# First two pairs of each gate/up chunk in another order, and half of the layer norm beside them

## The diff under test

Pair 0 of each chunk: its block products run in the order b11, b21, t2, t1, t3, b22, t4 (before: b11, b21, t1, t2, b22, t3, t4), with the casts, splits, copies and sums of ScalarE and DVE in an order to match; the copy of b11's product comes before the rest's copy and silu. Pair 1: the cast and split of its b11 come before the signs of the rest, and its first product with silu and its t4 are made before its section. The normalisation of half 1 of y (tokens 512 to 1023 of a chunk) of the chunk before, on DVE and ScalarE, moves from between pair 0 and the rest into the sections of pairs 1 and 2, and its stores behind the loads of pairs 2 to 5. In every section the split of b21 moves one pair ahead. inner8 is laid out tile by tile (tile, half, token instead of half, tile, token), with the rest as tile 0. GpSimd spreads its first two groups in exchanged order. On ScalarE, DVE and SyncE some sections leave the loop.

```diff
 W_OPS = ("b11", "t1", "t2", "b22", "t3", "b21", "t4")
 X_OPS = ("a11", "s1", "s2", "s4", "s3", "a12", "a22")
-FIRST_OPS = ("b11", "b21", "t1", "t2", "b22", "t3", "t4")
-X_ORDER = ("a11", "a12", "s3", "a22", "s1", "s2", "s4")
+FIRST_OPS = ("b11", "b21", "t2", "t1", "t3", "b22", "t4")
+X_ORDER = ("a11", "a12", "s3", "a22", "s2", "s1", "s4")
...
+FIRST_COPIES = (1, 0, 3, 2)
+FIRST_SUMS = (0, 2, 1, 3)
...
-        sb(gate_up, "inner8", [P, 2, ICH, HT], I8)
+        sb(gate_up, "inner8", [P, ICH, 2, HT], I8)
...
     def copy_count(chunk, n, step):
+        if isinstance(n, int) and n == 0:
+            return chunk * COPY_SEQ + 1 + FIRST_COPIES.index(step)
         return chunk * COPY_SEQ + 1 + n * COPIES + step
     def sum_count(chunk, n, step):
+        if isinstance(n, int) and n == 0:
+            step = FIRST_SUMS[step]
         return chunk * SUM_SEQ + 2 + n * SUM_STEPS + step
...
+    def packed(half, tiles):
+        return inner8[:, tiles.start + 1:tiles.stop + 1, half, :]
...
-            loop(sp, 0, (PAIRS - 3) // 2, load_two, peel=0)
+            beside_stores = 2 if chunk > 0 else 0
+            for i in range(beside_stores):
+                load_two(i)
+            if chunk > 0:
+                store_half(chunk - 1, 1)
+            loop(sp, beside_stores, (PAIRS - 3) // 2 - beside_stores, load_two, peel=0)
...
-                for name in ("s3", "s1"):
+                for name in ("s3", "s2"):
                     load_x_op(chunk + 1, name)
                 sp.wait_ge(piece_done[0], (chunk + 1) * KT)
-                for name in ("a22", "s2"):
+                for name in ("a22", "s1"):
                     load_x_op(chunk + 1, name)
                 sp.wait_ge(piece_done[1], (chunk + 1) * KT)
                 load_x_op(chunk + 1, "s4")
-            for half in range(2):
-                for n in range(HK):
-                    t, by_act = half * HK + n, n // 2
-                    sp.wait_ge(normed[by_act], chunk * HK + 2 * half + n % 2 + 1)
-                    row = chunk * FCH + t * P
-                    sp.dma_start(out[row:row + P, :], y[half][:, n, :]).then_inc(y_stored[2 if half else by_act], 16)
-                if half == 0 and not last:
-                    sp.wait_ge(y_stored[0], 16 * 2 * (chunk + 1))
-                    load_pair(1, 1)
+            store_half(chunk, 0)
+            if last:
+                store_half(chunk, 1)
+            else:
+                sp.wait_ge(y_stored[0], 16 * 2 * (chunk + 1))
+                load_pair(1, 1)
...
+            spread(chunk, 1, slice(2, 10))
+            pool.wait_ge(multiplied, product_count(chunk, n_last, "t2"))
             spread(chunk, 0, slice(8, 16))
-            pool.wait_ge(multiplied, product_count(chunk, n_last, "t2"))
-            spread(chunk, 1, slice(2, 10))
...
-            act.wait_ge(summed, sum_count(chunk, n, 0))
+            if not (isinstance(n, int) and n == 0):
+                act.wait_ge(summed, sum_count(chunk, n, 0))
+            elif chunk > 0:
+                act.wait_ge(summed, chunk * SUM_SEQ)
             nc.scalar.copy(first_sum, product_ps(par)["b11"]).then_inc(copied, 1)
         def copy_second(chunk, p):
             n, par, h = p
             act.wait_ge(multiplied, product_count(chunk, n, "t1"))
-            if isinstance(n, int) and n == 0:
-                act.wait_ge(silu_ready, place(chunk, 0) * 2)
-            else:
+            if not (isinstance(n, int) and n == 0):
                 act.wait_ge(product, place(chunk, n))
             nc.scalar.copy(both_up[:, 1, :], product_ps(par)["t1"]).then_inc(copied, 1)
...
             n, par, h = p
             act.wait_ge(multiplied, product_count(chunk, n, "t2"))
+            if isinstance(n, int) and n == 0:
+                act.wait_ge(silu_ready, place(chunk, 0) * 2)
             nc.scalar.copy(both_up[:, 0, :], product_ps(par)["t2"]).then_inc(copied, 1)
...
-        def section(chunk, p, rows, after):
-            copy_first(chunk, p)
-            take_signs(place(chunk, p[0]), rows)
-            copy_second(chunk, p)
+        def section(chunk, p, rows, after, opened=False):
+            if opened:
+                copy_second(chunk, p)
+                take_signs(place(chunk, p[0]), rows)
+            else:
+                copy_first(chunk, p)
+                take_signs(place(chunk, p[0]), rows)
+                copy_second(chunk, p)
...
+            cast_x(chunk, "a22", range(HK))
+            cast_x(chunk, "s2", range(HK))
+            copy_first(chunk, first(0))
+            cast_w(chunk, first(0), "t2")
             copy_rest(chunk)
-            cast_x(chunk, "a22", range(HK))
             cast_w(chunk, first(0), "t1")
-            cast_x(chunk, "s1", range(HK))
             if chunk == 0:
                 take_turned(per_u - 1, 1)
-            cast_w(chunk, first(0), "t2")
-            cast_x(chunk, "s2", range(HK))
+            cast_x(chunk, "s1", range(HK))
+            cast_x(chunk, "s4", range(HK))
             rest_silu(chunk)
-            copy_first(chunk, first(0))
+            cast_w(chunk, first(0), "t3")
+            rest_up(chunk)
+            copy_sum(chunk, first(0))
             cast_w(chunk, first(0), "b22")
             copy_second(chunk, first(0))
-            cast_x(chunk, "s4", range(HK))
-            copy_sum(chunk, first(0))
-            for name in ("t3", "t4"):
-                cast_w(chunk, first(0), name)
-            if chunk > 0:
-                take_root(act, chunk - 1, 1)
-                norm_rows(act, chunk - 1, 1)
-            else:
+            cast_w(chunk, first(0), "t4")
+            cast_w(chunk, first(1), "b11")
+            if chunk == 0:
                 act.wait_ge(biased[1], per_u)
             take_signs(place(chunk, 0), REST)
-            for name in ("b11", "t1", "t2", "b22", "t3", "b21"):
+            for name in ("t1", "t2", "b22"):
                 cast_w(chunk, first(1), name)
             silu_first(chunk, first(0))
             silu_second(chunk, first(0))
-            cast_w(chunk, first(1), "t4")
+            copy_first(chunk, first(1))
+            for name in ("t3", "b21", "t4"):
+                cast_w(chunk, first(1), name)
             def two(i):
                 for more in range(2):
                     p = in_loop(i, more)
                     after = (p[0] + 1, 1 - p[1], p[2] + 1 if p[1] else p[2])
                     section(chunk, p, P, after)
-            loop(act, 0, n_last // 2 - 1, two, peel=0)
+            section(chunk, first(1), P, first(2), opened=True)
+            if chunk > 0:
+                take_root(act, chunk - 1, 1)
+            section(chunk, first(2), P, first(3))
+            if chunk > 0:
+                norm_rows(act, chunk - 1, 1)
+            loop(act, 1, n_last // 2 - 2, two, peel=0)
             section(chunk, first(n_last - 1), P, first(n_last))
...
-            dve.wait_ge(copied, chunk * COPY_SEQ + 1)
+            dve.wait_ge(copied, chunk * COPY_SEQ + 2)
             dve.wait_ge(rest_multiplied, 3 * chunk + 3)
...
+            if stored:
+                dve.wait_ge(half_turned, 2 * stored)
...
         def inner8_tile(n):
-            return inner8[:, :, bass.ds(n, 1), :].rearrange("p h a t -> p h (a t)")
-        def section(chunk, p, before, after):
-            make_t(chunk, p, "t4")
-            multiply_pair(chunk, before)
-            split_w(chunk, p, "b21")
+            return inner8[:, bass.ds(n + 1, 1), :, :].rearrange("p a h t -> p h (a t)")
+        def section(chunk, p, before, after, opened=False):
+            if not opened:
+                make_t(chunk, p, "t4")
+                multiply_pair(chunk, before)
             split_w(chunk, p, "t4")
...
                 split_w(chunk, after, "t3")
+                split_w(chunk, after, "b21")
...
+            split_w(chunk, first(0), "t2")
+            split_x(chunk, "s2", range(HK))
             split_w(chunk, first(0), "t1")
             split_x(chunk, "s1", range(HK))
-            split_w(chunk, first(0), "t2")
+            split_x(chunk, "s4", range(HK))
             sum_rest(chunk)
-            split_x(chunk, "s2", range(HK))
             make_t(chunk, first(0), "t3")
+            split_w(chunk, first(0), "t3")
             split_w(chunk, first(0), "b22")
-            split_x(chunk, "s4", range(HK))
-            split_w(chunk, first(0), "t3")
             make_t(chunk, first(0), "t4")
+            multiply_rest(chunk)
             split_w(chunk, first(0), "t4")
-            sum_first_up(chunk, first(0))
-            sum_second_up(chunk, first(0))
-            if chunk > 0:
-                finish_half(dve, chunk - 1, 1)
-            multiply_rest(chunk)
+            split_w(chunk, first(1), "b11")
             make_t(chunk, first(1), "t1")
             make_t(chunk, first(1), "t2")
-            split_w(chunk, first(1), "b11")
+            sum_second_up(chunk, first(0))
             split_w(chunk, first(1), "t1")
             split_w(chunk, first(1), "t2")
```

(58 more changed lines are left out.)

## The program it belongs to

```python
xf = x / 128.0
gate = einsum('bsh,ih->bsi', xf, w_gate)        # 2752 x 1024 weights
up = einsum('bsh,ih->bsi', xf, w_up)
inter_q = trunc(clip(silu(gate) * up * 128.0, -128.0, 127.0)).astype(int8)
down = einsum('bsi,hi->bsh', inter_q.astype(float32), w_down)
out = trunc(clip(down * 128.0, -128.0, 127.0)).astype(int8)
x = layernorm(x + out)
```

## Baseline

| | |
|---|---|
| median of 3 runs | 2022.28 us (2021.46 to 2024.93) |
| profiled execution, own time | 2019.73 us |
| its span | 2017.9 us |
| TensorE matmul busy | 1955.0 us, 97% of the span |
| DVE busy | 1357.1 us, 67% |
| ScalarE busy | 975.8 us, 48% |
| GpSimd busy | 160.8 us, 8% |
| granted TensorE clock, mean | 0.992 |

### Profiler output for the unedited kernel

How to read it: one execution, slowest core, us unless ns; L and a number is a source line. 1 busy time by engine, 2 the same in 40 slices (tenths; PEclk the granted TensorE clock), 3 DMA queues, 4 the chain that set the end, 5 groups by cost and what they waited for, 6 DMA issues and landing times.

```text
span 2017.9 us, 29082 instructions
## 1 busy us (share of the span) xinstructions
PE 1955.0 (97%) x10376; PEld 1591.7 (79%) x10376; DVE 1357.1 (67%) x1879; ACT 975.8 (48%) x1278; POOL 160.8 (8%) x92
## 2 busy tenths in 40 slices
PE   8999999999998999899999999999799999999997
PEld 6878888788877778778888888888688888888885
DVE  3234676576677876787777777566877777776446
ACT  4235565566666752544444445223744444445222
POOL 0001211111113322000000002000000000002000
PEclk9999999999999999999999999999999999999998
DMA  6459469669678459311111113654411111114222
GB/s 203 142 185 259 132 179 232 190 180 234 187 204 220 156 164 295 115 63 42 62 42 61 62 42 94 222 162 158 149 60 62 43 61 62 42 42 159 75 73 90
DMA packets 211151, 262.61 MB, mean 130 GB/s; under 512 B 107792, under 2 KB 165264, under 8 KB 207120
## 3 DMA queue, kind: packets, MB, share of 16 engines
q1 hardware_dynamic: 211088, 261.77, 42.8%
HBM read 198.82 MB, written 62.91 MB: 130 GB/s over the span
## 4 chain that ended last, share of the span: by engine, by line
PE 82%; DVE 6%; SPq 4%; DMA 4%; issue 2%; ACT 2%; ACTq 0%; DVEq 0%; POOL 0%
PE bank L2077 40%; PE tile_ps L860 23%; PE bank L2118 16%; PE bank L1163 1%; DMA w_raw<-in_w_qkv 1%; DMA x1t_scratch<-x_tok 1%; SPq L412 1%; PE pv_ps L883 1%; DMA v_in<-qkv_scratch 1%; PE scores_ps L872 1%; SPq L385 1%; DVE v_diag L736 1%; SPq L1183 1%; SPq L402 1%; DVE x_lo L721 1%
## 5 line engine op out<-in xcount | busy, mean ns | idle before, releaser
L860 PE MATMUL tile_ps<-x_hi,w_hi 128*128 128x512 f32 x768 | 302.5, 394 | 9.7 <-DVE x_lo L721 9.5
L860 PE MATMUL tile_ps<-x_lo,w_hi 128*128 128x512 f32 x768 | 299.5, 390 | 0.0
L860 PE MATMUL tile_ps<-x_hi,w_lo 128*128 128x512 f32 x768 | 299.4, 390 | 0.0
L726 DVE TENSOR_TENSOR w_lo<-w_raw,w_hi 128x1024 fp32r<-128x1024 f32 x96 | 126.0, 1312 | 232.3 <-ACT w_hi L584 231.2
L2118 PE MATMUL bank<-inner,down_hi 128*128 128x512 f32 x704 | 226.8, 394 | 1.4 <-DVE down_lo L1675 1.4
L2118 PE MATMUL bank<-inner,down_lo 128*128 128x512 f32 x672 | 215.3, 391 | 0.0
L2077 PE MATMUL bank<-s_hi,t_hi 128*128 128x512 f32 x504 | 199.8, 396 | 7.2 <-issue 3.7
L2077 PE MATMUL bank<-s_hi,t_lo 128*128 128x512 f32 x504 | 198.2, 393 | 0.0
L2077 PE MATMUL bank<-s_lo,t_hi 128*128 128x512 f32 x504 | 196.7, 390 | 0.0
L860 PEld LDWEIGHTS tile_ps<-x_hi,w_hi 128*128 128x128 f32 x768 | 144.5, 188 | 44.7 <-DVE w_lo L726 7.9
L860 PEld LDWEIGHTS tile_ps<-x_hi,w_lo 128*128 128x128 f32 x768 | 144.4, 188 | 30.5
(11 more groups left out here) (175 smaller groups left out, 3722.8 us busy)
## 6 DMA issues: line engine op xcount, KB each, us to landing
w_raw<-in_w_qkv SPq DMA_DIRECT2D x96, 512.0 KB, 4.0
pair_raw<-in_w_gu SPq DMA_DIRECT2D x84, 512.0 KB, 4.3
qkv_scratch<-stage SPq DMA_DIRECT2D x96, 256.0 KB, 3.0
down_raw<-in_w_d SPq DMA_DIRECT2D x32, 704.0 KB, 4.2
q_in<-qkv_scratch SPq DMA_DIRECT2D x32, 256.0 KB, 6.8
k_in<-qkv_scratch SPq DMA_DIRECT2D x32, 256.0 KB, 9.7
v_in<-qkv_scratch SPq DMA_DIRECT2D x32, 256.0 KB, 12.4
o_scratch<-o_out SPq DMA_DIRECT2D x16, 512.0 KB, 7.4
```

What stands on the lines that cost most here:

```text
L726: nc.vector.tensor_tensor(w_lo[s][:], w_raw[s][:], w_hi[s][:].bitcast(F32), ALU.subtract).then_inc(w_ready[s], 1)
L860: last = nc.tensor.matmul(tile_ps[s][:], w[s][:, k, :], x[:, k, :], start=(k == 0 and n == 0), stop=(k == KT - 1 and n == 2))
```

## A guess before measuring

TensorE, busy 97% of the span, was taken to bound the kernel. Of about 20 us of pauses and lowered clock, some 5 us stay and 15 go: 2022.3 - 15 = 2007 us, 2002 to 2014 us in 8 of 10 cases.

## On the chip

The kernel now needs 0.91% less time.

The kernel takes 2003.44 us (median of 4 runs, 2002.36 to 2005.06) against 2021.87 us for the kernel before on the same occasions: a ratio of 0.9909, 95% interval 0.9895 to 0.9922. That is 18.4 us or 0.9% faster.

A forecast was written before the change was run, and what follows sets the result against it.

The forecast's parts named there:

- only TensorE's pauses in the first pairs and its clock behind them can move the end: TensorE, busy 97% of the span, bounds the kernel; about 20 us of pauses and lowered clock lie on the path.
- which operation removes which pause: First two pairs of each gate/up chunk: the moves remove the 9.0 and 3.5 us and most of the 5.4 us.
- three moves: b11's product copied earlier, pair 1's b11 cast and split earlier, normalisation moved into pairs 1 and 2: 15 us go.
- 9.0 us in front of pair 1's b11: TensorE's pauses on the low parts of pair 1's b11, over both chunks; forecast to be removed.
- 3.5 us on the copy of its product: TensorE's pauses on the copy before pair 1's t2, over both chunks; forecast to be removed.
- a wait at t3: t3 waits for the rest's silu, its copy and the copy of t2's product: about 2.5 us in chunk 1, less in chunk 0.
- the prediction's first move: ScalarE copies b11's product before it turns to the rest product; no separate size given.
- the gaps of DVE and ScalarE there take it in: Sections of pairs 1 and 2, where DVE and ScalarE have gaps, take the normalisation of half 1 of y.
- the strongest way to the slower side: Splits hold t3 8 us per chunk, clock 2.4 us each, normalisation 4 us: 25 against 20, 2027 us; slower 0.05.
- t4's wait: Added wait at t4, put at 1 us in each chunk.
- The mis-sized term: Chunk 1, behind the 6.8 us pause: twelve matmuls every 0.43 us instead of 0.23 us, 2.4 us more, to be removed.

## Looking back

### Why the prediction came out right, and where its reasons failed

The prediction was 2007 us, faster, in a range of 2002 to 2014 us; the kernel takes 2003.4 us.

**What bounds the kernel.** The prediction said that only TensorE's pauses in the first pairs and its clock behind them can move the end. The two gate/up stages lost 9.3 and 8.3 us, the down projection nothing, and TensorE is as busy as before. Right.

**The main cause.** The change is faster because the chain of DVE and ScalarE work from a chunk's start to pair 0's product (silu(gate) times up, on DVE) ends earlier: 38.1 and 40.1 us after the chunk's first matmul instead of 46.8 and 48.4 us, 8.7 us (chunk 0) and 8.3 us (chunk 1) sooner. The new order inside pairs 0 and 1 brings most of the gain: with it alone, the normalisation put back in front of pair 1, the kernel still took 2008.0 us; with the order put back and only the normalisation moved it took 2016.7 us, against 2003.4 us for the change and about 2021 us before. By stages, the order is worth 9.3 us in chunk 0 and 3.3 us in chunk 1, the normalisation's move 5.0 us on top of it (3.7 us without the new order).

That the chain is what counts rests on the traces. In the kernels before and after and in five variants of them the gate/up stage ends 382.7 to 385.7 us behind pair 0's product, whether that lies at 38 or at 48 us. With the normalisation put back into the chain of chunk 1 alone, chunk 0 kept its product at 38.1 us and its 420.9 us, and in chunk 1 the product went from 40.1 to 45.7 us and the stage from 423.4 to 428.4 us. The product's place is a milestone and no proof by itself, since delays of TensorE ahead of it move it too.

**The step that failed: which operation removes which pause.** The prediction named three moves (pair 0's b11 product copied earlier, pair 1's b11 cast and split earlier, the normalisation taken out of the way) and let them remove the pauses named beside them: 9.0 us in front of pair 1's b11 and 3.5 us on the copy of its product. In the rest of the new order it saw only a cost, a wait at t3. With pair 1's b11 cast and split early and nothing else, the kernel before became no faster (ratio 1.0013): the pauses went on to t1 and t2. With the early b11 and the early copy of its product undone, the changed kernel took 2004.9 us, which the noise doesn't tell from 2003.4 us, and no wait for b11 came back; the two together were worth 2.2 us in the trace of chunk 0 and nothing in chunk 1. The pause was the meeting point with a late chain, and its row named only the link at which they met. The sum came out near all the same, because nearly all these pauses did go, whatever removed them; so far the agreement is luck.

**What shortened the chain.** In chunk 0 DVE waited 11.1 us inside it before and 3.9 us after; in chunk 1 the normalisation's 4.8 us left it, and DVE's waits there fell from 5.8 to 3.5 us. No single wait is the answer: taking away DVE's longest one (4.0 us behind ScalarE's wait for a store) moved it one step on and left the time as it was (ratio 1.0005). Which of the other exchanges inside pair 0 matter was not taken apart; among them is the prediction's first move, the earlier copy of pair 0's b11 product, which no run made alone (the pauses of 2.3 and 1.4 us behind that copy, in front of pair 0's t2, are gone). The traces show that the splits of s2 and s4 now come in front of the rest's sums, and that the rest's multiplication comes in front of pair 0's sums, 8.4 us (chunk 0) and 8.0 us (chunk 1) earlier than it did. ScalarE waited for it in chunk 0, with the casts of pair 1 standing behind that wait before; total, times and longest, before and after:

```profile
ACT mag L1502 <- DVE val L1815: 5.0, 1, 5.0
...
ACT mag L1529 <- DVE val L1853: 0.7, 1, 0.7
```

**The normalisation beside pairs 1 and 2.** The prediction said that the gaps of DVE and ScalarE there take it in. After the change the only listed pauses behind pair 0 are 0.6 and 0.5 us in front of pair 1's t4 and 0.4 us in front of pair 2's t2 of chunk 1. Right; the strongest way to the slower side, which had it stretch pairs 1 and 2 by 4 us and t3 wait 8 us in each chunk, did not come.

**The new wait at t3.** Pair 0's t3 now waits for the rest's sums, which come behind two more splits. Forecast at about 2.5 us in chunk 1 and less in chunk 0; measured 2.75 and 0.16 us. t4's wait was forecast at 1 us in each chunk and measured 1.30 us in chunk 0 and none listed in chunk 1.

**The size.** 15 us were forecast, 18.4 us measured by the medians and 17.6 us in the two stages of the traces. The pauses were sized well: some 13 of 17.9 us were to go, 12.3 us went. The mis-sized term is the clock: the prediction counted twelve slow matmuls in chunk 1, 2.4 us. Chunk 0 had them as well. TensorE's clock in stretches of the kernel before (stretch, length, busy times of TensorE, its weight loads, DVE, ScalarE and GpSimd, granted clock, DMA share, GB/s), behind the 2.3 us pause at t2 and the 2.1 us pause at pair 1:

```profile
840.00:845.00 5.00, 4.64 (x13) 3.69 (x14) 3.19 (x5) 3.45 (x8) 0.00 (x0) 0.66 0.00 0
...
857.00:861.00 4.00, 4.00 (x12) 3.15 (x11) 3.83 (x7) 2.10 (x5) 0.00 (x0) 0.57 0.00 0
```

and of the changed kernel in and around the same stretches:

```profile
840.00:875.00 35.00, 32.95 (x142) 26.11 (x141) 31.44 (x45) 20.60 (x32) 0.00 (x0) 1.00 0.16 61
```

Fourteen matmuls of chunk 0 ran 0.43 us apart instead of 0.23 before, none after; in chunk 1 ten wholly slow ones before and five after. That is 19 times 0.20 = 3.8 us, beside 12.3 us of listed pauses (18.0 before and 5.7 after in the gate/up stages). The remaining 1.5 us were not taken apart; single matmuls next to the pauses and the slow stretches, neither 0.23 nor 0.43 us apart, are part of them. The Trainium skill says in "TensorE: Matmul & The Clock Gate", section "Wait — 56ns, not 53.3ns?", that matmuls of 512 columns follow each other every 426.7 ns at 1.2 GHz and every 215.7 ns at 2.4 GHz. The trace agrees on the lower level (0.43 us, granted clock 0.50 from 841 to 843 us) and shows 0.23 us for these fp32r matmuls on the upper one.

### What to carry to other kernels

A row that says "TensorE waited for this operation" can name no more than the place where two chains met. Before an operation is moved, follow the engine that released the pause back, and compare the place of a later milestone of its chain (here pair 0's product, counted from the stage's start): if the milestone doesn't move, the pause only goes to the next operation, as the 9.0 us in front of pair 1's b11 went on to t1 and t2 when b11 alone was prepared earlier. Work that has slack later, as the 4.8 us of normalisation here, is best taken out of the chain altogether; and a pause is to be priced with the matmuls at half clock behind it, wherever the trace shows them.

### What was not expected

Pauses of nearly the same length had different consequences for the clock. In the kernel before, pauses of 2.30 and 2.13 us in chunk 0 had seven matmuls 0.43 us apart behind them (right after the first, from the sixth matmul on after the second); the next pause of 2.13 us, in front of pair 1's t2, and one of 2.06 us in chunk 1 of a kernel that had only the normalisation moved were followed by matmuls 0.23 us apart. So the price of a single pause of about 2 us was 0 or 1.4 us (seven times 0.20), and only the trace of the run itself tells which.

In the kernel before with only pair 1's b11 prepared early the listed pauses grew by only 0.4 us, but 31 matmuls were wholly slow against 24 before: in that trace the pauses cost more clock at their new places. The kernel came out 0.1% slower (ratio 1.0013, interval 1.0000 to 1.0025); that the clock is the reason was not shown, since one execution of each was traced.
